# Products of the node stage padded to 128 rows, with four identity products a pass

### Which function is being tuned?

```python
for layer in (L0, L1, L2):
    x = layernorm(x + self_product(x) + messages(x[src], edge_attrs -> dst))
s2, v2 = eq_layernorm(x + merge(ps, pv))            # ps, pv: attention over edges
fs, fv = eq_linear(s2, v2, f1_ws, f1_bs, f1_wv)     # 64 -> 192 scalars, 32 -> 64 vectors
sc, fv = silu(fs[:, :128]), fv * sigmoid(fs[:, 128:])[:, :, None]
os_, ov = eq_linear(sc, fv, f2_ws, f2_bs, f2_wv)
out = layernorm(x + x + merge(ps, pv) + merge(os_, ov))
```

### Which lines change?

Every buffer that is an operand of a node-stage product, and every weight matrix of one, gets 128 rows; the rows beyond the old height are zeroed, and the products take all 128. Writers still fill the old rows only. Products against the identity (transposes) keep their 125 rows. In `hidden`, each pass gets four more products of the 128x128 identity with itself, written to columns of the product bank that nothing reads. The feed-forward buffers of the last attention stage are padded too.

```diff
-            ("s_t", [S + 1, lanes, W]),
-            ("v_t", [V, lanes, W]),
+            ("s_t", [128, lanes, W]),
+            ("v_t", [128, lanes, W]),
...
-            ("hid_v2", [S + 1, lanes, W]),
+            ("hid_v2", [128, lanes, W]),
...
-    act.activation(f["s_t"][:, n, :], a[0:S + 1, 0:W], ACT.Copy)
+    act.activation(f["s_t"][0:S + 1, n, :], a[0:S + 1, 0:W], ACT.Copy)
...
-                        ("f1_s", [S + 1, 256]), ("f1_v", [V, 256]), ("f2_v01", [128, V]), ("f2_v2", [S + 1, F]),
+                        ("f1_s", [128, 256]), ("f1_v", [128, 256]), ("f2_v01", [128, V]), ("f2_v2", [128, F]),
...
-                            ("self_s", [S + 1, S + 1]), ("self_v", [V + 1, V + 2]), ("lin_s", [S + 1, 2 * S]),
+                            ("self_s", [128, S + 1]), ("self_v", [128, V + 2]), ("lin_s", [S + 1, 2 * S]),
...
-    s0_t = sb("nodes_s0_t", [S + 1, lanes, W])
-    v0_t = sb("nodes_v0_t", [V + 1, lanes, W])
-    s_t = sb("nodes_s_t", [S + 1, lanes, W])
-    v_t = sb("nodes_v_t", [V + 1, lanes, W])
+    s0_t = sb("nodes_s0_t", [128, lanes, W])
+    v0_t = sb("nodes_v0_t", [128, lanes, W])
+    s_t = sb("nodes_s_t", [128, lanes, W])
+    v_t = sb("nodes_v_t", [128, lanes, W])
...
-            v.memset(ffn["hid_v2"][S:S + 1, :, :], 1.0)
-            v.memset(z[:, 1:4, :, ROW - 1:ROW], 0.0).then_inc(ready, 1)
+            v.memset(z[:, 1:4, :, ROW - 1:ROW], 0.0)
+            for x in (s0_t, v0_t, s_t, v_t, ffn["s_t"], ffn["v_t"]):
+                v.memset(x[:, :, :], 0.0)
+            v.memset(ffn["hid_v2"][:, :, :], 0.0).then_inc(ready, 1)
+            v.wait_ge(ready, 1)
+            v.memset(ffn["hid_v2"][S:S + 1, :, :], 1.0).then_inc(ready, 1)
...
             prime(pe, t, "pe")
+            pe.wait_ge(ready, 2)
...
                 ffn_hidden(pe, ffn, t, i + 1, n)
+                for _ in range(4):
+                    pe.matmul(banks[2 + n % 2][:, 384:512], w["ident"][:, :], w["ident"][:, :], start=True, stop=True)
```

More of the change, by code:

```diff
@@ L293, in ffn_copy_turned @@
     act.wait_ge(t["pe"][n], count_at(t, i, "pe", "ffn_turned"))
-    act.activation(f["s_t"][:, n, :], a[0:S + 1, 0:W], ACT.Copy)
-    act.activation(f["v_t"][:, n, :], a[0:V, W:2 * W], ACT.Copy).then_inc(t["act"][n], 1)
+    act.activation(f["s_t"][0:S + 1, n, :], a[0:S + 1, 0:W], ACT.Copy)
+    act.activation(f["v_t"][0:V, n, :], a[0:V, W:2 * W], ACT.Copy).then_inc(t["act"][n], 1)
 def ffn_activate(act, f, t, i, n):
@@ L438, in _ @@
             v.memset(w["f1_v"][:, :], 0.0)
+            v.memset(w["f1_s"][:, :], 0.0)
             v.wait_ge(ident_made, 2)
@@ L452, in _ @@
             for c in range(3):
-                v.tensor_scalar(w["f1_v"][:, c * 64:(c + 1) * 64], f1v[:, :], w["mod3"][:, c:c + 1], w1[:, 0:1],
+                v.tensor_scalar(w["f1_v"][0:V, c * 64:(c + 1) * 64], f1v[:, :], w["mod3"][:, c:c + 1], w1[:, 0:1],
                                 ALU.mult, ALU.mult)
@@ L477, in _ @@
             for l in range(3):
-                v.tensor_copy(w[f"self_v{l}"][:, 0:V + 1], banks[l][0:V + 1, 0:V + 1])
+                v.tensor_copy(w[f"self_v{l}"][0:V + 1, 0:V + 1], banks[l][0:V + 1, 0:V + 1])
                 v.tensor_copy(w[f"self_s{l}"][S:S + 1, :], banks[l][S:S + 1, 128:128 + S + 1])
@@ L569, in _ @@
                 sp.sem_inc(out_stored[n], 16)
-            sp.wait_ge(ready, 1)
+            sp.wait_ge(ready, 2)
             def load_x(n, i):
@@ L576, in load_x @@
                 rows = bass.ds(i * T + J * n, J)
-                sp.dma_start(s0_t[:, n, :].rearrange("f (j p) -> f j p", j=J), x_t[0:VS, rows, :]
+                sp.dma_start(s0_t[0:VS, n, :].rearrange("f (j p) -> f j p", j=J), x_t[0:VS, rows, :]
                              ).then_inc(x_loaded[n], 16)
-                sp.dma_start(v0_t[:, n, :].rearrange("f (j p) -> f j p", j=J), x_t[MEAN:X, rows, :]
+                sp.dma_start(v0_t[0:V + 1, n, :].rearrange("f (j p) -> f j p", j=J), x_t[MEAN:X, rows, :]
                              ).then_inc(x_loaded[n], 16)
@@ L727, in _ @@
             prime(act, t, "act")
+            act.wait_ge(ready, 2)
             def copy(l):
@@ L731, in copy_turned @@
                     act.wait_ge(t["pe"][n], count_at(t, i + 1, "pe", f"turned{l}"))
-                    act.activation(s_t[:, n, :], banks[n % 2][0:S + 1, 0:W], ACT.Copy)
-                    act.activation(v_t[:, n, :], banks[n % 2][0:V + 1, W:2 * W], ACT.Copy
+                    act.activation(s_t[0:VS, n, :], banks[n % 2][0:S + 1, 0:W], ACT.Copy)
+                    act.activation(v_t[0:V + 1, n, :], banks[n % 2][0:V + 1, W:2 * W], ACT.Copy
                                    ).then_inc(t["act"][n], 1)
@@ L1486, in add_up @@
                     c, bank = slice(j * P, (j + 1) * P), banks[2 * n + j]
-                    pe.matmul(bank[0:P, 192:192 + VS], e["ds_t"][:, n, c], w[f"self_s{l}"][:, :],
+                    pe.matmul(bank[0:P, 192:192 + VS], e["ds_t"][:, n, c], w[f"self_s{l}"][0:S + 1, :],
                               start=True, stop=True)
                     ins = pe.matmul(bank[0:P, 192 + MEAN:192 + X], e["dv_t"][:, n, c],
-                                    w[f"self_v{l}"][:, 0:X - MEAN], start=False, stop=True, skip_group_check=True)
+                                    w[f"self_v{l}"][0:V + 1, 0:X - MEAN], start=False, stop=True, skip_group_check=True)
                 one(ins, n)
@@ L2351, in _ @@
         def _(v):
-            v.memset(ffn["hid_v2"][S:S + 1, :, :], 1.0)
+            for x in (ffn["s_t"], ffn["v_t"], ffn["hid_v2"]):
+                v.memset(x[:, :, :], 0.0)
             v.memset(e["sums"][:, :, :, :], 0.0).then_inc(ready, 1)
+            v.wait_ge(ready, 1)
+            v.memset(ffn["hid_v2"][S:S + 1, :, :], 1.0).then_inc(ready, 1)
             prime(v, t, "dve")
@@ L2466, in _ @@
             ident = w["ident"][0:P, 0:P]
-            pe.wait_ge(ready, 1)
+            pe.wait_ge(ready, 2)
             def add_up(n, i):
```

### What does the profiler show before the change?

One profiled execution on the slowest core, in us unless ns is written; L12 is line 12 of the kernel. 1 busy time (PEld: TensorE's weight loads), 2 busy tenths in 40 slices (PEclk: granted clock), 3 DMA queues, 4 the chain that ended last, 5 costly groups with the idle time before them and its releaser, 6 DMA issues. The chain is left out here.

```text
span 12939.5 us, 239328 instructions
## 1 busy us (share of the span) xinstructions
PE 11360.1 (88%) x58771; PEld 10419.3 (81%) x58771; DVE 8158.8 (63%) x40524; ACT 4423.0 (34%) x16207; POOL 5973.5 (46%) x8005
## 2 busy tenths in 40 slices
PE   8999999999999999978878888788876888885998
PEld 7999999999999999967767777677765777775888
DVE  4555555555555555567766666566666888886776
ACT  3444444444444444422222222122222222221222
POOL 2333333333333333366766666566664444442443
PEclk5555555555555555589987878777777888887999
DMA  2222222222222222222221111111111111111111
GB/s 62 72 73 73 73 73 73 73 73 73 73 73 73 73 72 73 66 52 55 55 47 44 43 43 43 40 43 42 43 40 35 40 39 39 40 40 39 54 53 48
DMA packets 919771, 722.88 MB, mean 56 GB/s; under 512 B 453930, under 2 KB 871438, under 8 KB 919328
## 3 DMA queue, kind: packets, MB, share of 16 engines
q1 hardware_dynamic: 721696, 522.17, 14.7%
q0 software_dynamic: 197632, 196.80, 6.4%
HBM read 363.73 MB, written 360.00 MB: 56 GB/s over the span
## 5 line engine op out<-in xcount | busy, mean ns | idle before, releaser
L668 DVE SCALAR_TENSOR_TENSOR nodes_z<-bank,nodes_z 125x162 f32<-125x162 f32 x2400 | 816.0, 382 | 1473.6 <-PE bank L807 1473.5
L127 PE MATMUL bank<-ident 128*128 128x128 f32 x10000 | 1598.0, 314 | 93.8 <-PEq L876 59.0
L127 PEld LDWEIGHTS bank<-ident 128*128 128x128 f32 x10000 | 1546.9, 230 | 158.5 <-issue 59.6
L807 PE MATMUL bank<-self_v,nodes_v_t 97*125 97x98 f32 x4800 | 1634.6, 444 | 0.0
L805 PEld LDWEIGHTS bank<-self_s,nodes_s_t 65*125 65x125 f32 x4800 | 1351.2, 332 | 69.7 <-issue 1.1
L805 PE MATMUL bank<-self_s,nodes_s_t 65*125 65x65 f32 x4800 | 1337.2, 381 | 0.9 <-ACT nodes_v_t L733 0.9
L807 PEld LDWEIGHTS bank<-self_v,nodes_v_t 97*125 97x125 f32 x4800 | 1303.0, 331 | 0.0
L743 ACT ACTIVATE nodes_x<-nodes_z 125x161 f32<-125x161 f32 x2400 | 1006.8, 426 | 818.6 <-DVE nodes_z L668 818.6
L1140 POOL DMA_INDIRECT edge_rows<-table,edge_ends_now x832 | 1029.5, 1237 | 395.2 <-POOL edge_ends_now L1133 203.1
L626 POOL TENSOR_SCALAR nodes_x<-nodes_z,nodes_factor,nodes_offset 125x161 f32<-125x161 f32 x800 | 374.7, 478 | 1289.1 <-DVE nodes_offset L687 1289.1
L1183 POOL DMA_INDIRECT table<-edge_new,edge_into_now x600 | 740.3, 1234 | 482.5 <-issue 441.4
(11 more groups left out here) (486 smaller groups left out, 33424.9 us busy)
## 6 DMA issues: line engine op xcount, KB each, us to landing
table<-nodes_z SPq DMA_DIRECT2D x1200, 160.2 KB
nodes_z<-rows SPq DMA_DIRECT2D x400, 160.2 KB
out<-nodes_res SPq DMA_DIRECT2D x400, 156.2 KB
nodes_v_t<-x_t SPq DMA_DIRECT2D x400, 94.7 KB
edge_dst_row<-dst SPq DMA_DIRECT2D x300, 122.1 KB
dest_rows<-kept SPq DMA_DIRECT2D x100, 316.4 KB
nodes_s_t<-x_t SPq DMA_DIRECT2D x400, 63.5 KB
kept<-att_keep SPq DMA_DIRECT2D x100, 218.8 KB
```

What stands on the lines that cost most here:

```text
L127: pe.matmul(banks[2 * ((n + lead) % LANES) + odd][:, 0:128], w["ident"][:, :], w["ident"][:, :], start=True, stop=True)
L668: ins = v.scalar_tensor_tensor(z[:, l + 1, k, 0:A + 1], banks[2 + n % 2][0:P, o:o + A + 1], z[:, l, k, A:A + 1], z[:, l, k, 0:A + 1], ALU. ...
L807: ins = pe.matmul(banks[2 + n % 2][0:P, o + MEAN:o + A + 1], xv[:, n, c], w[f"self_v{l}"][:, :], start=False, stop=True, skip_group_check= ...
```

### What were the times without the change?

| | |
|---|---|
| time, median of three (lowest to highest) | 12,945.26 us (12,937.16 to 12,947.41) |
| the profiled execution: time, span | 12,941.25 us, 12,939.5 us |
| mean granted TensorE clock of the profiled execution | 0.704 |
| busy share of the span: TensorE, its weight loads | 88%, 81% |
| busy share: VectorE, ScalarE, GpSimd | 63%, 34%, 46% |
| layer products of the node stage (lines 805 and 807) | 1,337.2 and 1,634.6 us busy |
| identity products of line 127 (edge and attention stages) | 10,000 records, 1,598.0 us busy |
| store of the output rows | 400 issues, one for each pass |

### What was predicted before the run?

The prediction took half-clock TensorE in the node stage as the bound: 400 x (13.49 - 8.9) = 1,840 us saved, 15 added for zeroing, so 12,945 became 11,120, stated as 11,150 us for some half-clock stretches; 8 in 10 within 10,900 to 11,750.

### What happened to the run time?

Run time went down by 2.8%.

| | before | after |
|---|---|---|
| time, median of three | 12,945.26 us | 12,590.44 us (12,573.81 to 12,593.86) |
| span of the profiled execution | 12,939.5 us | 12,572.1 us |
| mean granted TensorE clock | 0.704 | 0.861 |
| last node-stage record of line 338 | 5,493.5 us | 5,126.7 us |

The ratio is 0.9724, 95% interval 0.9702 to 0.9746: faster by 2.8%, or 355 us, where 1,795 us were forecast.

A forecast was written before the change was run, and what follows sets the result against it.

The forecast's parts named there:

- TensorE at half clock set the node stage before: Node stage: TensorE busy all 2,000 us at clock 0.50, 13.49 us a pass, and nothing else waits long.
- the taller products and the identity products would win 2.4 GHz for nearly the whole stage: Node stage: full-height work, not busy time alone, earns the clock; the change supplies it, lifting 0.50 to 2.4 GHz.
- nearly half: Node stage before: the share of products said to have 65 to 97 rows, given as why its clock stayed 0.50.
- a product's time halves and its height costs nothing: Node-stage products: padding adds rows, not columns, so no TensorE time; a 65-row and 97-row pair takes 0.41 us, not 0.84.
- VectorE's 7.2 and TensorE's 7.7 us a pass: Node stage after: VectorE needs 0.534 x 13.49 = 7.2 us, TensorE 13.49 / 2 + 1.0 = 7.7 us.
- at 87% busy a pass takes 8.9 us: Node stage after: TensorE and VectorE wait in order, so TensorE is 87% busy as in the edge stage; 8.9 us a pass.
- TensorE's own term: Node stage after: TensorE work of 7.7 us a pass, half of 13.49 plus 1.0 for four identity products.
- The price if the clock had stayed: Node stage, strongest way to slower: clock stays 0.50, identity products cost 400 x 2.0 = 800 us, about 13,750; slower: 0.10.

### Why was the prediction wrong?

The prediction was 11,150 us, with a range of 10,900 to 11,750. The measured 12,590 us lies far above it, though on the forecast side.

**That TensorE at half clock set the node stage before: right.** TensorE was busy for all of 2,000 us at a granted clock of 0.50, which is 1.2 GHz, and a pass of 250 nodes took 13.49 us. Each pass loads its transposed rows in two transfers, of 65 and 97 partitions. With these cut into 64, 96 and two single ones in the kernel before, the time moved only by a factor of 0.9989 and the pass stayed at 13.49 us.

**That the taller products and the identity products would win 2.4 GHz for nearly the whole stage: right in its way, too high in its size.** The clock of the stage rose from 0.50 to 0.88. In one pass of the trace it fell in a stop of TensorE of 2.66 us and was still 0.50 over the 3.5 us from 3,016.0, with TensorE busy. The step took the padding and the identity products together. With the padding alone the clock was 0.82 and the time 12,547 us, so the padding carries the whole gain. With the identity products alone it was 0.75 and 12,699 us (one execution), so they would have done part of it. Of the old kernel's products in 400 us a little over half (536 of 1,007) have 65 to 97 rows, not "nearly half". The Trainium skill, "TensorE: Matmul & The Clock Gate", section "Part 1: The HAM clock gate", says that a monitor sets the clock by how busy TensorE has been. By busy time alone the stage before would have run at full clock. The trace has 0.50 at 100% busy, so the measurement decides; padding of 65 and 97 rows to 128, with not one more column, took it to 0.82.

**That a product's time halves and its height costs nothing: right.** A pair of a 65-row and a 97-row product took 0.84 us from start to start at half clock, and 0.41 to 0.44 us padded to 128 rows at the full clock. Unpadded at the full clock, with the identity products alone, such a pair took 0.42 us.

**That VectorE's 7.2 and TensorE's 7.7 us a pass come next, so that at 87% busy a pass takes 8.9 us, with DMA listed at 24% and left out of the sum: wrong, and this is the step that failed.** The pass took 12.53 us. The share of 24% is a mean over 16 engines. The load of 97 partitions keeps a single one: the trace has its 97 packets of 1,000 B one after another, 41 to 43 ns apart. While the changed kernel waits for its loads, the share is 0.07, one engine in sixteen, at 24 GB/s. In bursts the share is 0.31, five engines of sixteen, and the five transfers of 125 partitions in each pass (one load and four stores) account for these. By the Trainium skill, "DMA: Bandwidth & Descriptors", section "Why a DMA increments its semaphore by 16 and not by 1", a transfer takes the lowest-numbered engines, so the one engine is also among the five. By that rule and the 24 GB/s its work is an estimated 11.1 us a pass: 82% of the old pass of 13.49 us, where it hid behind TensorE, and 88% of the new one of 12.53 us. Counted from 1,000 to 3,000 us, no DMA packet at all was in flight for 7.3% of the time before and for 0.5% after. In place of waiting mostly for TensorE, VectorE waited 238 of 1,000 us for the loads, and TensorE behind it fell to 75% busy. TensorE's own term was short too: with stops and a clock of 0.88 it was busy 0.747 x 12.53 = 9.4 us a pass.

**The main cause of the measured outcome** is thus that the faster clock freed about 1 us a pass and no more, because one DMA engine's work and the load's wait for it took over as the bound. Three measurements show it. With none or eight identity products in place of four, the changed kernel took 12,547 and 12,548 us (the latter in one execution), so TensorE's work did not matter. With its loads of 65 and 97 partitions cut into 64, 96 and two single ones, the same bytes in two more transfers, it took 11,537 us, a pass of 10.02 us. With the loads issued two thirds of a pass earlier and not cut, it took 12,109 us, a pass of 11.42 us. There VectorE still waited for the loads, a packet was in flight at every moment from 1,000 to 3,000 us, and the pass came down only to near the engine's estimated 11.1 us. So the engine's work, and not the place of the load, sets all but 1.1 us of the changed kernel's pass. Those 1.1 us went with the earlier issue; what makes them up is not shown.

**That the engines would be 87% busy: nearly right once the load is out of the way.** With the loads cut, TensorE was 85% busy and VectorE used 0.714 x 10.02 = 7.15 us a pass, as forecast. TensorE took 0.847 x 10.02 = 8.5 us, not 7.7, in part since the clock was 0.94 and not 1.00. Waits of 120 us in 1,000 for the load remained, and the pass was 10.02 us, not 8.9. What these waits hang on was not tested; four to six DMA packets were in flight for 75% of the time there, so the five engines of the 125-partition transfers are the first to look at. That this other kernel's 11,537 us lie inside the range given for the change does not bear the forecast out.

**The price if the clock had stayed: not put to the test.** Four identity products a pass on a full engine at half clock were to cost 800 us. The 2.0 us a pass behind that held, as four of them took 1.90 us in a stretch at half clock. No kernel showed that case, as even they alone raised the clock to 0.75.

### What carries over to other kernels?

Before a mean DMA share is read as spare room, look at short windows where it falls: a floor of 0.07, about one sixteenth, under a wait for a transfer is one engine working alone. Count each transfer's partitions first: 97 and 65 against 96 and 64 were worth 1,053 us here, once TensorE no longer hid it, and nothing while it did. And when an engine is to be doubled in speed, bound the next pass by every resource one by one, single DMA engines too.

### What did the runs show of the hardware?

- TensorE can be busy without a gap and stay at 1.2 GHz: 2,000 of 2,000 us at a granted clock of 0.50, with 65, 96 and 97 rows in many of its products. The same columns with 128 rows got 0.82, though TensorE was then busy only 73% of the time.
- A short stop costs clock as well: in a stop of 2.66 us the clock fell, to 0.53 in the window of its last microsecond, and it was 0.50 for the 3.5 us behind it with TensorE busy, in a stage that averages 0.88.
- A transfer of 97 partitions ran on one DMA engine, its packets of 1,000 B 41 to 43 ns apart (24 GB/s); cut into 96 and one, no such row is left.
- The issue of a DMA can hold SyncE: for the same load 0.70 us in the median in the changed kernel, 5.09 us with the loads issued early, and 0.26 us with the transposed rows cut and the loads in their old place.
